# Masks, small tables and a scale row of the expert-lookup stage in PSUM, with engine orders laid out anew

**Trace summary.** The page is one execution under the profiler, slowest core; times in us unless marked ns, Lnnn a source line. Parts: engine busy times, 40 slices in busy tenths (PEclk is TensorE's granted clock), DMA queues, the critical chain, the costliest instruction groups (busy, mean ns, idle before and its releaser), DMA issues.

```text
span 796.8 us, 13109 instructions
## 1 busy us (share of the span) xinstructions
PE 666.5 (84%) x3588; PEld 546.7 (69%) x3589; DVE 599.3 (75%) x1435; ACT 388.6 (49%) x750; POOL 472.1 (59%) x428
## 2 busy tenths in 40 slices
PE   6898397988777887777886799999835999999994
PEld 5785174676555676555675678888625899999993
DVE  3786999999999999999999358899854455545540
ACT  3442575765666765666766445555510333223321
POOL 2114678766787666787677416777621555566551
PEclk9999789988889988889989799999955999999998
DMA  6522000000000000000000065656020111111120
GB/s 235 198 76 67 0 1 0 1 1 1 0 0 0 0 0 0 0 0 0 0 1 0 1 232 185 197 171 225 22 69 13 38 52 54 55 52 47 46 48 8
DMA packets 19729, 41.73 MB, mean 52 GB/s; under 512 B 4014, under 2 KB 12207, under 8 KB 19057
## 3 DMA queue, kind: packets, MB, share of 16 engines
q1 hardware_dynamic: 14400, 26.24, 10.2%
q0 software_dynamic: 3312, 8.13, 3.7%
q10 hardware_dynamic: 1984, 6.98, 2.5%
HBM read 37.14 MB, written 5.11 MB: 53 GB/s over the span
## 4 chain that ended last, share of the span: by engine, by line
PE 49%; DVE 28%; issue 13%; DMA 5%; POOL 2%; ACT 1%; DVEq 1%; SPq 0%; POOLq 0%; ACTq 0%
PE bank L1294 8%; DVE region L592 7%; DVE region L584 7%; PE bank L1160 6%; PE bank L1104 5%; PE table_dots L1280 4%; DMA region<-tokens,index_in 4%; DVE xn L347 3%; PE bank L1280 3%; PE bank L1153 3%; PE bank L1212 2%; PE bank L1043 2%; PE bank L1214 2%; DVE region L586 2%; PE bank L1194 2%
## 5 line engine op out<-in xcount | busy, mean ns | idle before, releaser
L431 POOL TENSOR_TENSOR region<-region 128x1024 f32<-128x1024 f32 x64 | 153.9, 2434 | 10.0 <-ACT region L928 10.0
L592 DVE TENSOR_TENSOR region<-region 128x1088 f32<-128x1088 f32 x64 | 156.8, 2452 | 0.0
L352 POOL TENSOR_TENSOR rstd<-ve,neg_half 128x1 f32<-128x1 f32 x71 | 39.3, 554 | 166.8 <-DVE ve L343 166.8
L901 ACT ACTIVATE region<-region,rz 128x1088 f32<-128x1088 f32 x64 | 75.2, 1201 | 64.4 <-DVE region L592 64.4
L440 POOL TENSOR_TENSOR region<-region 128x1088 f32<-128x1088 f32 x32 | 81.4, 2546 | 30.9 <-ACT region L901 30.9
L1294 PE MATMUL bank<-region 128*128 x368 | 83.4, 380 | 0.8 <-DVE region L822 0.8
L1104 PE MATMUL bank<-region 128*128 128x256 f32 x256 | 82.0, 479 | 0.8 <-DVE xs L600 0.8
L584 DVE SCALAR_TENSOR_TENSOR region<-region,table_dots 128x1024 f32<-128x1024 f32 x64 | 81.3, 1271 | 1.0 <-issue 0.8
L1153 PE MATMUL bank<-ident,region 128*128 128x128 f32 x128 | 28.2, 393 | 56.6 <-DVE region L630 56.6
L1294 PEld LDWEIGHTS bank<-region 128*128 128x128 f32 x368 | 68.1, 190 | 9.5 <-issue 1.2
L1104 PEld LDWEIGHTS bank<-region 128*128 128x128 f32 x256 | 61.9, 250 | 18.0 <-issue 6.7
(11 more groups left out here) (197 smaller groups left out, 1476.0 us busy)
## 6 DMA issues: line engine op xcount, KB each, us to landing
region<-in_w SPq DMA_DIRECT2D x32, 512.0 KB, 4.8
ctxb<-in_ctxT SPq DMA_DIRECT2D x32, 128.0 KB, 2.1
xs<-in_x SPq DMA_DIRECT2D x16, 128.0 KB, 2.3
tokens<-xs SPq DMA_DIRECT2D x16, 128.0 KB, 4.4
region<-in_demb ACTq DMA_DIRECT2D x1, 1024.0 KB, 4.9
region<-in_wup ACTq DMA_DIRECT2D x1, 1024.0 KB, 4.7
region<-in_wdn ACTq DMA_DIRECT2D x1, 1024.0 KB, 5.5
region<-in_uemb ACTq DMA_DIRECT2D x1, 1024.0 KB, 4.8
```

The costliest lines, as they stand in the source:

```text
L431: pool.tensor_tensor(grid[:, r, h, 0:HID].rearrange("p (a b) -> p a b", b=NK), simS[:, r, h * NK:h * NK + NX].unsqueeze(2).to_broadcast([P ...
L592: dve.tensor_tensor(picked[:, r, h], picked[:, r, h], grid[:, r, h], ALU.mult).then_inc(b["zz"], 1)
L901: act.activation(picked[:, q, h], picked[:, q, h], ACT.Silu, scale=rz[:, q, h:h + 1])\
```

**Starting point.**

| what | value |
|---|---|
| time, median of 3 runs | 798.25 us (796.39 to 801.81) |
| profiled execution, span (no other time of it is recorded) | 796.8 us |
| busy: TensorE, VectorE, ScalarE, GpSimd | 666.5, 599.3, 388.6, 472.1 us |

**Computes.**

```python
q = einsum('btd,ed->bte', hidden_states, W_q).reshape(b, t, 2, h, n).transpose(2, 0, 1, 3, 4)
sim = einsum('pbthn,hkpn->pbthk', q, keys)            # two lists of 64 scores for each head
scores_xy, idx_xy = top_k(sim, 8)
all_scores = sx[..., :, None] + sy[..., None, :]      # 64 candidates
all_idx = ix[..., :, None] * 64 + iy[..., None, :]
scores, pk = top_k(all_scores, 8)                     # the best 8
indices = take_along_axis(all_idx, pk)                # tables have 1024 rows: larger ones are clamped
w = silu(einsum('btd,bthkd->bthk', hidden_states, down_embed[indices]) * softmax(scores))
experts_states = einsum('bthk,bthkd->btd', w, up_embed[indices])
dense = einsum('bti,di->btd', silu(einsum('btd,id->bti', hidden_states, W_up)), W_down)
x = x + tanh(g_ffn[0]) * (dense + experts_states)     # hidden_states = layernorm(x)
```

**Change tried.** Masked products are written to PSUM (`masked`), which takes the place of the first two banks; `weigh` reads them from there. ScalarE's exponentials no longer overwrite the grid but go to `picked`, and no longer wait for the mask. Candidates below the eighth best get -1e30 added, so their exponentials are zero, and one multiplication weighs all 64 x 4 further candidates. The small top-8 tables and the reciprocal deviation lie in the masks' PSUM banks between uses. Banks of stages A and B are handed out anew, and VectorE, ScalarE, TensorE and GpSimd run stage B in another order.

```diff
-        banks = [ctx.enter_context(nc.psum_tensor(f"bank{i}", [P, BANK], F32)) for i in (0, 1)]
+        masked = ctx.enter_context(nc.psum_tensor("masked", [P, HID], F32))
...
+        x_top = masked[:, 0:HEADS * TOP].rearrange("p (h k) -> p h k", k=TOP)
...
+        rstd_row = masked[:, 3 * HEADS * TOP:3 * HEADS * TOP + 1]
+        below_top = masked[:, BANK:BANK + HEADS * PAIRS].rearrange("p (h k) -> p h k", k=PAIRS)
...
             def step_b(t, q, live):                     # GpSimd
                 if 3 in live:
-                    sum_pairs(t - 3, 1 - q, (0,))
+                    sum_heads(t - 3, 1 - q)
                 if 0 in live:
                     ln_rstd(pool, q, t, b["ve"], b["rstd"])
-                if 3 in live:
-                    sum_pairs(t - 3, 1 - q, (2,))
-                    sum_rest(t - 3, 1 - q)
...
             def pick(s, r, h):                          # VectorE
                 if h == 0:
                     dve.wait_ge(b["dots"], s + 1)
-                    wait(dve, b["st"], 2 * (s - 1))
+                    dve.wait_ge(b["far"], s + 1)
+                else:
+                    dve.wait_ge(b["zz"], HEADS * s + h)
                 dve.wait_ge(b["grid"], HEADS * s + h + 1)
-                least = top[:, r, h, TOP - 1:TOP]
-                dve.scalar_tensor_tensor(out=picked[:, r, h, 0:HID], in0=grid[:, r, h, 0:HID], scalar=least,
+                dve.scalar_tensor_tensor(out=masked[:, :], in0=grid[:, r, h, 0:HID], scalar=least[:, r, h:h + 1],
                                          in1=table_dots[:, :], op0=ALU.is_ge, op1=ALU.mult).then_inc(b["pick"], 1)
-                dve.scalar_tensor_tensor(out=picked[:, r, h, HID:GRID], in0=grid[:, r, h, HID:GRID], scalar=least,
-                                         in1=table_dots[:, HID - 1:HID].to_broadcast([P, PAIRS]),
-                                         op0=ALU.is_ge, op1=ALU.mult).then_inc(b["pick"], 1)
 
             def weigh(s, r, h):
                 dve.wait_ge(b["ex"], HEADS * s + h + 1)
-                dve.tensor_tensor(picked[:, r, h], picked[:, r, h], grid[:, r, h], ALU.mult).then_inc(b["zz"], 1)
+                dve.wait_ge(b["pick"], (HEADS + 1) * s + h + 1 + (h == HEADS - 1))
+                dve.tensor_tensor(picked[:, r, h, 0:HID], masked[:, :], picked[:, r, h, 0:HID], ALU.mult)\
+                   .then_inc(b["zz"], 1)
+
+            def weigh_far(s, r):
+                dve.wait_ge(b["ex"], HEADS * (s + 1))
+                dve.tensor_tensor(picked[:, r, :, HID:GRID], picked[:, r, :, HID:GRID],
+                                  table_dots[:, HID - 1:HID].unsqueeze(2).to_broadcast([P, HEADS, PAIRS]), ALU.mult)\
+                   .then_inc(b["pick"], 1)
...
+                    dve.wait_ge(b["rstd"], t + 1)
+                    dve.tensor_copy(rstd_row, rstd[:, q:q + 1]).then_inc(b["row"], 1)
...
-                    ln_apply(dve, xn[:, q], x_at(t), q, t, b["rstd"], b["xn"])
+                    dve.scalar_tensor_tensor(out=xn[:, q], in0=x_at(t), scalar=mv[:, q, 0:1],
+                                             in1=rstd_row.to_broadcast([P, D]), op0=ALU.subtract, op1=ALU.mult)\
+                       .then_inc(b["xn"], 1)
...
+                    dve.tensor_tensor(below_top, grid[:, r, :, HID:GRID],
+                                      top[:, :, TOP - 1:TOP].to_broadcast([P, HEADS, PAIRS]), ALU.is_lt)\
+                       .then_inc(b["below"], 1)
...
+                    dve.scalar_tensor_tensor(out=grid[:, r, :, HID:GRID], in0=below_top, scalar=-BEYOND,
+                                             in1=grid[:, r, :, HID:GRID], op0=ALU.mult, op1=ALU.add)\
+                       .then_inc(b["far"], 1)
...
+            def weight(p, q, h):                        # ScalarE
+                act.wait_ge(b["grid"], HEADS * p + h + 1)
+                act.activation(picked[:, q, h], grid[:, q, h], ACT.Exp, bias=nm[:, q, h:h + 1]).then_inc(b["ex"], 1)
```

VectorE's order in a step was: add the result, statistics, four picks, normalise, then the four weighings with the top-8 search between them. It is now pick 0, weigh 0, add the result, statistics, pick 1, weigh 1, sum into the last column, pick 2, further candidates, weigh 2, pick 3, weigh 3, row copy, top-8 search with normalisation in it. TensorE's order in a step, before and after:

```diff
-   transpose xn(t-1); up(t-2); sim(t-1); dense half (t-3); wait for picks, table dots(t-1);
-   wait for last, transposes of picked(t-3); dense half (t-3); table product (t-3)
+   sim(t-1); up(t-2); both dense halves (t-3); wait for last, transposes of picked(t-3);
+   wait for picks, table dots(t-1); transpose xn(t); table product (t-3)
```

More of the change, by code:

```diff
@@ L32 @@
 FAR = 4096.0
+BEYOND = 1e30
 def pipeline(eng, tiles, depth, step, peel=0, then=None):
@@ L100, in sem @@
             return ctx.enter_context(nc.semaphore(name))
-        banks = [ctx.enter_context(nc.psum_tensor(f"bank{i}", [P, BANK], F32)) for i in (0, 1)]
+        masked = ctx.enter_context(nc.psum_tensor("masked", [P, HID], F32))
         table_dots = ctx.enter_context(nc.psum_tensor("table_dots", [P, HID], F32))
-        banks += [None, None]
+        banks = [masked[:, 0:BANK], masked[:, BANK:HID], table_dots[:, 0:BANK], table_dots[:, BANK:HID]]
         banks += [ctx.enter_context(nc.psum_tensor(f"bank{i}", [P, BANK], F32)) for i in (4, 5, 6, 7)]
-        banks[2] = table_dots[:, 0:BANK]
-        banks[3] = table_dots[:, BANK:HID]
         xs = sb("xs", [P, T, D])
@@ L173, in build @@
         rsum = sb("rsum", [P, 2])
-        scoresA = banks[3:5]
-        outA = banks[6:8]
+        xTA, tqA = banks[6], banks[0]
+        scoresA = [banks[1], banks[3]]
+        outA = [banks[4], banks[7]]
         simS, at = carve(region1, at, 2, BANK)
@@ L190, in build @@
         rz = sb("rz", [P, 2, HEADS])
-        tail = sb("tail", [P, 2])
+        simB, yB = banks[6], banks[7]
+        x_top = masked[:, 0:HEADS * TOP].rearrange("p (h k) -> p h k", k=TOP)
+        c_top = masked[:, HEADS * TOP:2 * HEADS * TOP].rearrange("p (h k) -> p h k", k=TOP)
+        top = masked[:, 2 * HEADS * TOP:3 * HEADS * TOP].rearrange("p (h k) -> p h k", k=TOP)
+        rstd_row = masked[:, 3 * HEADS * TOP:3 * HEADS * TOP + 1]
+        below_top = masked[:, BANK:BANK + HEADS * PAIRS].rearrange("p (h k) -> p h k", k=PAIRS)
+        least = sb("least", [P, 2, HEADS])
         assert at <= E * KC * HID
@@ L322, in build @@
         a = sems("a", "ve rstd xn xT xTs tq tqs vw vws sc mx ex ri pt pts o u r x")
-        b = sems("b", "ve rstd xn xT xTs sim simS mx cand ext t8 nm d8 e8 z rz grid dots "
-                      "pick pickx ex zz act sum1 sum2 tail last st sts up act2 y x")
+        b = sems("b", "ve rstd row xn xT xTs sim simS mx cand edge t8 nm least d8 below far e8 z rz grid dots "
+                      "pick ex zz tz act sum1 sum2 last st sts up act2 y x")
         c = sems("c", "ones ve rstd xn ab xT xTs kv vb kex k1 kvm kvms qT qex q1 den deni "
@@ L428, in grids @@
                 pool.wait_ge(b["simS"], s + 1)
-                wait(pool, b["zz"], HEADS * (s - 1))
+                wait(pool, b["pick"], (HEADS + 1) * (s - 1))
+                wait(pool, b["ex"], HEADS * (s - 1))
                 for h in range(HEADS):
@@ L435, in grids, with sum_heads @@
                         ALU.add).then_inc(b["grid"], 1)
-            def sum_pairs(s, q, pairs):
-                for h in pairs:
+            def sum_heads(s, r):
+                for h in (0, 2):
                     pool.wait_ge(b["act"], HEADS * s + h + 2)
-                    pool.tensor_tensor(picked[:, q, h], picked[:, q, h], picked[:, q, h + 1], ALU.add)\
+                    pool.tensor_tensor(picked[:, r, h], picked[:, r, h], picked[:, r, h + 1], ALU.add)\
                         .then_inc(b["sum1"], 1)
-            def sum_rest(s, q):
                 pool.wait_ge(b["sum1"], 2 * s + 2)
-                pool.tensor_tensor(picked[:, q, 0], picked[:, q, 0], picked[:, q, 2], ALU.add)\
+                pool.tensor_tensor(picked[:, r, 0], picked[:, r, 0], picked[:, r, 2], ALU.add)\
                     .then_inc(b["sum2"], 1)
@@ L574, in step_a @@
                     dve.wait_ge(a["xT"], t)
[L575 removed]
+                    dve.tensor_copy(xT[:, 1 - q].rearrange("p k n -> p (k n)"), xTA[:, 0:D]).then_inc(a["xTs"], 1)
             def pick(s, r, h):
@@ L597, in step_b @@
                 L, F, B1, B2, FIN = (k in live for k in range(5))
+                if B1:
+                    pick(p, q, 0)
+                    dve.wait_ge(b["e8"], p + 1)
+                    dve.tensor_reduce(zsum[:, q], e8[:, q].rearrange("p (h k) -> p h k", k=TOP), AX.X, ALU.add)\
+                       .then_inc(b["z"], 1)
+                    weigh(p, q, 0)
                 if FIN:
                     dve.wait_ge(b["y"], t - 3)
-                    dve.scalar_tensor_tensor(out=x_at(t - 4), in0=banks[6][:, 0:D], scalar=gate[:, 2:3],
+                    dve.scalar_tensor_tensor(out=x_at(t - 4), in0=yB[:, 0:D], scalar=gate[:, 2:3],
                                              in1=x_at(t - 4), op0=ALU.mult, op1=ALU.add).then_inc(b["x"], 1)
@@ L612, in step_b @@
                     dve.reciprocal(rz[:, q], zsum[:, q]).then_inc(b["rz"], 1)
+                    weigh(p, q, 1)
+                if B2:
+                    dve.wait_ge(b["sum2"], s + 1)
```

(127 more changed lines are left out.)

40 lines of the change are left out of this document (9 added, 31 removed).

**After the run.** New time over old: 0.8746, so faster.

| | before | changed |
|---|---|---|
| median | 797.5 us (4 runs, 796.39 to 801.81) | 698.79 us (4 runs, 696.59 to 702.62) |
| ratio, 95% interval | | 0.8746 (0.8719 to 0.8773) |
| profiled execution: its time, its span | not recorded, 796.8 us | 702.62, 700.9 us |
| last result added in stage B (start, from the timeline) | 463.3 us | 367.3 us |
| one tile in the steady part of stage B | 23.89 us | 16.72 us |

The account below looks back on a forecast made before the run. VectorE was taken to set the lookup stage's pace at 23.8 us a tile; it would then need 18.8, with the period taken as 19.8 for gaps. Saving 4.0 us x 16 tiles = 64 gave 798 - 64 = 734 us, range 718 to 757.

Parts of the forecast that it names:

- The mechanism: Expert-lookup stage: VectorE loses about 1.3 us per weighing and 1.5 per normalisation sharing SBUF access with GpSimd; PSUM operands end it.
- The change saves 5.3 us a tile on the weighing and 1.5 on the normalisation.: VectorE, lookup stage: with PSUM operands four weighings fall from 2.59 to 1.27 us; with the normalisation 6.8 us a tile saved.
- VectorE then needs about 18.8 us a tile.: VectorE, lookup stage: 23.8 us a tile, less 6.8 saved, plus the additions of 0.8 and 1.0 us.
- The additions, taken as 0.8 + 1.0 us: VectorE, per tile: 0.8 us for small table work and row copy, 1.0 for weighings waiting on their masks through one buffer.
- GpSimd needs 17.9 us.: GpSimd, per tile: four grids at 2.46 us, three sums at 2.52 and 0.55 for the pow.
- TensorE needs about 18.2 us, since some of its 19.0 is work at a slow clock.: TensorE, per tile: 19.0 us holds slow-clock work (clock 0.85); estimated at 18.2 with fewer gaps.
- A period of three engines near 18.5 seldom closes without gaps: I take 19.8 us.: Lookup stage: the tile period was taken as 19.8 us, allowing for gaps above the three engines' needs.
- The saving of a tile taken 16 times: Whole kernel: 4.0 us saved a tile times 16 tiles, 64 us off 798.
- The way to the other side, engines chained in series by one mask buffer and new waits: Lookup stage: a tile costs 24.3 us despite shorter instructions, the kernel 806 us; slower by over 1% had chance 0.03.

**Why the prediction was wrong.**

**Main cause, measured.** In the kernel before, VectorE's weighings (two SBUF operands) and its normalisation took turns with GpSimd's instructions instead of running beside them, and each side's instructions were longer for it. A tile fell from 23.89 to 16.72 us, 7.2 us. The four weighings cost 10.55 us a tile over nine steady tiles and cost 4.89 after the change; the normalisation cost 1.91 and costs 0.46. Together that is 7.1 us (0.2 of it from the 64 columns fewer that are now weighed at a time); 1.3 us of idle time also went, and 0.9 us of small work and waits came in. When GpSimd, in the kernel before, filled its grid by memset (half as long, and reading nothing) instead of by a sum of scores, 53 us went away without a touch to VectorE's program.

The change ends the taking of turns by two means, of which neither gives the whole. The first is PSUM operands: with the mask back in SBUF the changed kernel takes 740.3 us, so this one is worth 40 us. That loss comes by way of GpSimd, which then is busy 172.3 of 173.0 us and sets the pace. The normalisation's operand is worth next to nothing once the mask is in SBUF. The second is the rest of the rebuild, by which weighings, normalisation and GpSimd's instructions fall at other times: with both operands in SBUF the kernel still takes 741.8 us against 799.2, 57 us less. Which line of the rebuild does it isn't isolated, and the small tables in PSUM are part of it; VectorE's interleaving alone, in the kernel before, gave 6 us, with the collisions moved to other instructions.

The prediction said 734 us, 718 to 757, and faster; it came out faster, at 698.8, below the range: 99 us saved where 64 were forecast. The mechanism was right, and the period was mis-sized: 19.8 us a tile was forecast, 16.7 measured. Of the 3.1 us between, 2.1 are the engines' needs, all three priced too high (18.8 us for the longest), and 1.0 is an allowance for gaps that didn't open. Step by step:

- *"The change saves 5.3 us a tile on the weighing and 1.5 on the normalisation."* Right in size: 5.66 and 1.44. Wrong in part as to the means: it gave both to the PSUM operands. Of the weighing's 5.66 us a tile, 2.85 came with the mask in SBUF (10.55 to 7.70), and all of the normalisation's did (1.91 to 0.40 us).
- *"VectorE then needs about 18.8 us a tile."* This is the term that failed by most. VectorE needs at most 16.5, the tile's time with half of TensorE's dense products left out. The sum began from 23.8 us, in which VectorE stood idle for 1.3 us, waiting for TensorE's result (11.9 us in nine tiles before, 0.0 after); that went as well. The additions, taken as 0.8 + 1.0 us, came to about 0.9: the further candidates 0.14, copies about 0.18, added waits at masks and weighings 0.62. And the saving was 7.1 where 6.8 were taken. Together: 23.89 - 5.66 - 1.44 - 1.32 + 0.94 = 16.4.
- *"GpSimd needs 17.9 us."* The 2.46 us of its grid was itself stretched by waiting for VectorE; undisturbed it takes 1.90, so the need is 15.7. A wait inside an instruction's duration was taken for work, on the one engine and not on the other, though the cause is common to both.
- *TensorE needs about 18.2 us, since some of its 19.0 is work at a slow clock.* Right in kind, too small in size: it was busy 19.7 us a tile before, at a mean clock of 0.86, and 16.7 after, at 1.00 and without a gap. The transposes of the sum and the eight dense products alone fell from 7.4 to 4.7 us a tile.
- *"A period of three engines near 18.5 seldom closes without gaps: I take 19.8 us."* No row stood behind this microsecond, and there was no gap at all: TensorE was busy 150.5 of 150.5 us. Without it the same sum gives 798 - 16 x 5.0 = 718 us, still too slow. With four of TensorE's eight dense products a tile left out the changed kernel took 702.4 us, no faster, for VectorE stands 0.2 us below.
- *The saving of a tile taken 16 times.* This was too many, and it hid part of the miss, by luck: with the right period, 16 x (23.8 - 16.7) = 114 us would have been forecast and 684 us. The nine steady tiles save 7.2 us each, but the other six steps between the stage's first and last result only 5.0 each (124.6 us in all before, 94.9 after).
- *The way to the other side, engines chained in series by one mask buffer and new waits.* It didn't come, but it is real: with the exponentials waiting for their mask again the kernel took 778.0 us. Their own buffer is what kept it away.

**What to carry to other kernels.**

When both VectorE and GpSimd work in SBUF, compare an instruction's duration with its duration while the other engine rests, on both engines, and price both at the resting value: each is stretched by the other. A PSUM operand took VectorE's large instructions out of the contest here (1.22 and 1.29 us beside GpSimd at work); so may an order that puts an instruction with one SBUF operand between two with two, but only if nothing else slides into the freed place. And with a measured busy time for every engine, subtract the waits it contains, take the largest as the period and give gaps a term of their own only where a row shows what would open one.

**What the runs showed of the hardware.**

**A short copy-like instruction can lose against four in a row.** The normalisation (one SBUF tensor, 256 columns) took 0.40 us undisturbed and 3.42 us beside four memsets of GpSimd, 0.95 us each: it started 0.35 us after the first and ended 0.15 us after the last. These are from a run of the kernel before in which GpSimd fills its grid with memsets; all nine steady tiles show it (3.44 us in the mean). The Trainium skill, "SBUF — State Buffer", "Who interferes with whom", lets `tensor_scalar` take the shared pair and block for the whole of the other's instruction; in this run it blocked for four of them. The weighing, with two SBUF operands, never met those memsets in the steady tiles, so the page's exception for GpSimd instructions that only write isn't shown here.

**TensorE's pause cost more than its length.** In one step of the kernel before, TensorE stood still for 4.05 us waiting for the last column, and the granted clock was 1.00, then 0.84, then 0.50 (1.2 GHz) in the windows of 252 to 254, 254 to 256 and 256 to 258 us. The eight transposes behind the pause took 1.97 us:

```profile
257.12 1.97 PE L1153 MATMUL bank<-ident,region 128*128 128x128 f32 x8 [4.05 <-DVE region L630]
```

In the kernel before with a grid of memsets the pause is 2.37 us, the mean clock over nine tiles 0.98, and the same transposes take 1.09:

```profile
251.96 1.09 PE L1149 MATMUL bank<-ident,region 128*128 128x128 f32 x8 [2.37 <-DVE region L626]
```

VectorE's wait for the result behind them was 1.3 us a tile in the first and 0.06 in the second. So part of VectorE's idle time was probably TensorE's slow clock, which followed on VectorE's own lateness; no run changed the clock alone.
